# Picks per attention chunk 5, 5, 5, 4 instead of 5, 5, 5, 5, and VectorE's long attention instructions with one operand in PSUM

**Profiler page.** How to read it: one execution, slowest core, us unless ns; L and a number is a source line. 1 busy time by engine, 2 the same in 40 slices (tenths; PEclk the granted TensorE clock), 3 DMA queues, 4 the chain that set the end, 5 groups by cost and what they waited for, 6 DMA issues and landing times.

```text
span 14850.7 us, 206681 instructions
## 1 busy us (share of the span) xinstructions
PE 12498.7 (84%) x55055; PEld 10547.9 (71%) x55055; DVE 8387.8 (56%) x15554; ACT 8083.5 (54%) x11412; POOL 9578.6 (64%) x9608
## 2 busy tenths in 40 slices
PE   3999999995699999999299999999749999899984
PEld 2887788874588787888288888888636666666663
DVE  5555555554355555555255555555536666666665
ACT  3666666663466666666166666666425555555552
POOL 5666666666666666666666666666666666666664
PEclk6999999997799999999599999999879999999997
DMA  2333333332222222222122222222223333333331
GB/s 85 81 80 83 83 80 82 81 80 56 48 48 50 49 48 48 50 48 48 34 47 47 49 48 49 49 48 48 43 74 92 92 90 92 92 92 92 92 90 49
DMA packets 875718, 979.36 MB, mean 66 GB/s; under 512 B 332167, under 2 KB 654133, under 8 KB 875381
## 3 DMA queue, kind: packets, MB, share of 16 engines
q1 hardware_dynamic: 539524, 728.33, 18.0%
q0 software_dynamic: 307888, 198.91, 9.3%
q10 hardware_dynamic: 28224, 51.21, 0.9%
HBM read 624.17 MB, written 353.40 MB: 66 GB/s over the span
## 4 chain that ended last, share of the span: by engine, by line
PE 71%; issue 14%; DVE 7%; another core or an unknown queue 5%; POOL 1%; ACT 0%; DVEq 0%; DMA 0%; SPq 0%; ACTq 0%; POOLq 0%
PE bank L932 59%; PE bank L929 11%; DVE u_sb L1721 1%; POOL nodebuf L759 1%; DVE adf L1685 1%; DVE s_b L1711 1%; PE bank L973 1%; DVE xw L1680 1%; DVE xw L1689 1%; PE bank L964 0%; PE xw L964 0%; DVE pc L1698 0%; DVEq L109 0%; ACT x_nm L1017 0%
## 5 line engine op out<-in xcount | busy, mean ns | idle before, releaser
L932 PE MATMUL bank<-tab,oh 128*128 128x448 f32 x35280 | 8153.7, 375 | 753.5 <-issue 740.9
L828 POOL DMA_INDIRECT g<-table,idx x6435 | 6565.6, 1020 | 3276.9 <-issue 1821.8
L932 PEld LDWEIGHTS bank<-tab,oh 128*128 128x128 f32 x35280 | 6783.9, 193 | 1736.2 <-issue 1091.5
L1107 ACT ACTIVATE oh<-nodebuf 128x896 fp32r<-128x896 bf16 x2940 | 2662.0, 944 | 3803.2 <-remote 2185.3
L1595 DVE TENSOR_REDUCE g<-bank 128x32 f32<-128x480 f32 x2940 | 1828.5, 650 | 3882.1 <-remote 2242.8
L1100 ACT ACTIVATE nodebuf<-nodebuf,key_at 128x640 bf16<-128x640 f16 (+1 forms) x5488 | 3890.4, 789 | 30.3 <-DMA nodebuf<-keys_g 3.7
L828 POOL DMA_INDIRECT g<-tablex,idx x2341 | 2208.6, 943 | 1470.0 <-issue 703.5
L932 PE MATMUL bank<-tab,oh_x 128*128 128x448 f32 x9408 | 2168.2, 381 | 25.3 <-issue 24.8
L932 PEld LDWEIGHTS bank<-tab,oh_x 128*128 128x128 f32 x9408 | 1864.6, 198 | 223.5 <-issue 35.8
L929 PE MATMUL bank<-tab,oh 128*128 128x480 f32 x5880 | 1835.8, 392 | 204.0 <-issue 164.8
L929 PEld LDWEIGHTS bank<-tab,oh 128*128 128x128 f32 x5880 | 1139.4, 194 | 355.3 <-issue 221.1
(11 more groups left out here) (298 smaller groups left out, 6935.1 us busy)
## 6 DMA issues: line engine op xcount, KB each, us to landing
state<-o_sb SPq DMA_DIRECT2D x585, 288.0 KB
g<-table,idx POOLq DMA_INDIRECT x6435
auxx<-wide SPq DMA_DIRECT2D x97, 1056.0 KB
xd_in<-auxx SPq DMA_DIRECT2D x194, 512.0 KB
nodebuf<-keys_g SPq DMA_DIRECT2D x588, 160.0 KB
nodebuf<-keys_g SPq DMA_DIRECT2D x588, 150.0 KB
xe_t<-in_edge_attr SPq DMA_DIRECT2D x196, 256.0 KB
vmax<-o_sb ACTq DMA_DIRECT2D x194, 256.0 KB
```

Of the source, the lines that this page charges most:

```text
L828: eng.indirect_dma_start(o, None, t[:, :], bass.IndirectOffsetOnAxis(ap=idx[k][:, j:j + 1], axis=0)).then_inc(e_g[k][j // (W // 2)], 16)
L932: last = eng.matmul(o[:, 0:FR], hot[:, b, at], tab[:, a, b * FR:(b + 1) * FR], start=False, stop=(b == LB - 1 and a == 1))
L1107: eng.activation(hot[:, :, at], far[:, :, at], ACT.Relu, scale=-2.0, bias=1.0).then_inc(E["oh"], 1)
```

**Old kernel.**

| | before |
|---|---|
| median of 3 runs | 14856.04 us (14847.35 to 14863.92) |
| profiled execution | 14852.51 us, span 14850.7 us |
| mean granted TensorE clock | 0.922 |
| TensorE matmul busy | 12498.7 us, 84% |
| TensorE weight load busy | 10547.9 us, 71% |
| GpSimd busy | 9578.6 us, 64% |
| VectorE busy | 8387.8 us, 56% |
| ScalarE busy | 8083.5 us, 54% |

**Reference program.**

```python
def _gat(x, src, dst, W, att_s, att_d, bias, heads, ch, slope):      # three times
    h = (x @ W.T).reshape(n, heads, ch)
    a_s, a_d = (h * att_s[None]).sum(-1), (h * att_d[None]).sum(-1)
    logits = leaky_relu(a_s[src] + a_d[dst], slope)
    ex = exp(logits - segment_max(logits, dst)[dst])
    alpha = ex / (segment_sum(ex, dst)[dst] + 1e-16)
    return segment_sum(alpha[:, :, None] * h[src], dst).reshape(n, heads * ch) + bias
...
x = layernorm(x + gat(elu(gat(elu(gat(x))))))
e_feat = concatenate([x[src], x[dst], edge_attr])                    # the edge MLP
v = relu(e_feat @ W1 + b1) @ W2 + b2
x = layernorm(x + maximum(segment_max(v, dst), x))
```

**Modification.**

`PICKS` becomes (5, 5, 5, 4): in every fourth chunk TensorE picks four columns and GpSimd gathers twelve. One-hot slot and bank now both go by the number of the pick within its chunk, and what last used a slot is found by the new function `used`, so the fifth slot and bank rest in the fourth chunk, and after that chunk the others are used again after four picks. In PSUM one bank and the two banks of `xw` become `wide3`, three banks in a row; it holds the scan's input `XS` (single now, no longer two buffers in SBUF) and a copy of the attention row, `ATT`. The weights that ScalarE wrote into `XS` go to a small SBUF buffer `WT` and are moved into `XS` by VectorE, one more instruction a chunk. Copies that were tensor_tensor max of a tile with itself become tensor_reduce over one element.

```diff
--- before.py
+++ after.py
@@ -54,12 +54,12 @@
 HALF = NC // 2
 ROUND = float(3 * 2 ** 22)
 SEL = 4
-PICKS = (5, 5, 5, 5)
+PICKS = (5, 5, 5, 4)
 SA = max(PICKS)
 AHEAD = [sum(PICKS[:k]) for k in range(NB)]
 GROUP = sum(PICKS)
 RING = 5
-assert GROUP % RING == 0 and len(PICKS) == NB
+assert SA == RING and len(PICKS) == NB
 ES = N_EDGES // P
 PART_G = {8: 1, 10: 2, 12: 3, 14: 4}
 PART_X = {7: 1, 10: 2, 13: 3}
@@ -95,6 +95,12 @@
 def nth(layer, i, k, c):
 
     return i * GROUP + (layer * NI * GROUP + AHEAD[k] + c)
+
+
+def used(layer, i, k, c):
+
+    kp = max(x for x in range(k - NB, k) if PICKS[x % NB] > c)
+    return nth(layer, i - (kp < 0), kp % NB, c + 1)
 
 
 def nth_x(x, c):
@@ -258,7 +264,7 @@
             return at0 - n
 
         ad_all = gat[:, carve(2 * NC * W):at0].rearrange("p (c j h) -> p c j h", c=NC, h=2)
-        XS = [carve(SRL) for b in range(2)]
+        WT = [carve(2 * W) for b in range(2)]
         PCF = [carve(SRL) for b in range(2)]
         SO = [carve(SRL) for b in range(2)]
         T1 = carve(W * F)
@@ -330,13 +336,17 @@
         sel_v = [(pc, h_sb[0], h_sb[1], r_sb[0], r_sb[1])[t // 5] for t in range(KT)]
         tdx = g + xd_in + [view(dm_t, 0, [[HID, W], [1, HID]])]
 
-        bank = [ctx.enter_context(nc.psum_tensor(f"bank{k}", [P, 512], fp32)) for k in range(6)]
-        xw = ctx.enter_context(nc.psum_tensor("xw", [P, 2, 512], fp32))
+        bank = [ctx.enter_context(nc.psum_tensor(f"bank{k}", [P, 512], fp32)) for k in range(5)]
+        wide3 = ctx.enter_context(nc.psum_tensor("wide3", [P, 3, 512], fp32))
+        bank.append(wide3[:, 0, :])
+        XW = 512
+        XS, ATT = 0, SRL
+        assert ATT + F <= 2 * 512
 
         p_r = bank[0:2]
         p_join = bank[5]
-        p_hid, p_v = (bank[2][:, :], xw[:, 1, :]), bank[3]
-        p_xd = xw[:, 0, :]
+        p_hid, p_v = (bank[2][:, :], wide3[:, 2, :]), bank[3]
+        p_xd = wide3[:, 1, :]
         p_t, p_n = bank[0], bank[1:5]
         p_sel = [bank[4], bank[5], bank[2]]
         p_start, p_next = bank[5][:, 0:NT], bank[5][0:P - 1, P:P + 2]
@@ -350,7 +360,7 @@
         q_row = [sem(f"q_row{k}") for k in range(KT)]
 
         E = {n: sem("e_" + n) for n in (
-            "logit", "dif", "exp", "sc", "mul", "s", "ts", "fill", "st0", "st1",
+            "logit", "dif", "exp", "sc", "w", "mul", "s", "ts", "fill", "st0", "st1",
             "href", "hi", "lo", "lk0", "lk1", "far", "oh", "sel", "red")}
         q_idx = [sem(f"q_idx{k}") for k in range(NB)]
         q_ad = [sem(f"q_ad{q}") for q in range(NPIECE)]
@@ -934,8 +944,7 @@
 
             def picks(layer, i, k):
                 for c in range(PICKS[k]):
-                    done = nth(layer, i, k, c + 1)
-                    pick(bank[(AHEAD[k] + c) % RING][:, 0:FB], oh, c, done, done - RING)
+                    pick(bank[c][:, 0:FB], oh, c, nth(layer, i, k, c + 1), used(layer, i, k, c))
 
             for layer in range(3):
                 if layer:
@@ -963,7 +972,7 @@
                     need(eng, M["rel"], v * 2 + (h - 1))
                     eng.matmul(p_hid[h][:, 0:cols(v)], w_hid[:, h, :], xe_t[b][:, 0:cols(v)], start=True, stop=False)
                     need(eng, M["rt"], v + 1)
-                    o = view(bank[2], 0, [[w, SQ], [1, SEL]]) if h == 0 else view(xw, L, [[w, SQ], [1, SEL]])
+                    o = view(bank[2], 0, [[w, SQ], [1, SEL]]) if h == 0 else view(wide3, XW + L, [[w, SQ], [1, SEL]])
                     eng.matmul(o, w_src[:, h, :], x_turn[b].rearrange("p (s j) -> p s j", j=SEL), start=False, stop=True).then_inc(M["phid"], 1)
 
             def back(v):
@@ -1120,15 +1129,13 @@
 
                 def hots(i, k):
                     for c in range(PICKS[k]):
-                        kp = (k - 1) % NB
-                        same = min(c + 1, PICKS[kp])
-                        one_hot(oh, c, i * NB + (layer * NC + k + 1), nth(layer, i - (k == 0), kp, same))
+                        one_hot(oh, c, i * NB + (layer * NC + k + 1), used(layer, i, k, c))
 
                 def exps(i, k):
                     n, b = i * NB + (layer * NC + k), k % 2
                     need(eng, E["dif"], n + 1)
                     need(eng, E["s"], n - 1)
-                    eng.activation(view(gat, XS[b] + (HF - 1) * SL + 1, [[HF * SL, 2], [1, W]]),
+                    eng.activation(view(gat, WT[b], [[W, 2], [1, W]]),
                                    view(gat, DIF[b], [[W, 2], [1, W]]), ACT.Exp).then_inc(E["exp"], 1)
                     eng.activation(view(gat, PCF[b] + 1, [[HF * SL, 2], [SL, HF], [1, W]]),
                                    view(gat, DIF[b] + 2 * W, [[W, 2], [0, HF], [1, W]]), ACT.Exp).then_inc(E["exp"], 1)
@@ -1315,7 +1322,7 @@
             link(v_.tensor_scalar(rows_below[:, :], rows_below[:, :], 0.5, SAMPLES / 2 - 1, ALU.mult, ALU.add))
             link(v_.tensor_scalar(rows_below[:, :], rows_below[:, :], 0.0, float(L), ALU.max, ALU.mult))
             eng.wait_ge(S["acc"], 1)
-            v_.tensor_tensor(view(start_nm, 0, [[BLK, NBLK], [1, BLK]]), view(bank[5], 0, [[BLK, NBLK], [1, BLK]]),
+            v_.tensor_tensor(view(start_nm, 0, [[BLK, NBLK], [1, BLK]]), view(wide3, 0, [[BLK, NBLK], [1, BLK]]),
                              view(rows_below, 0, [[1, NBLK], [0, BLK]]), ALU.add).then_inc(S["start"], 1)
             eng.wait_ge(S["start"], 1)
             v_.tensor_copy(end_nm[:, 0:NT - 1], start_nm[:, 1:NT])
@@ -1567,6 +1574,9 @@
                 def at(off, dims):
                     return view(gat, off, dims)
 
+                def xs(off, dims):
+                    return view(wide3, off, dims)
+
                 def fill(q):
                     a, b = q * PIECE, min(ES, (q + 1) * PIECE)
                     eng.wait_ge(q_ad[q], 16 * (layer + 1))
@@ -1585,6 +1595,7 @@
                     v_.memset(at(LM, [[SL, 2]]), -BIG)
                     v_.memset(at(SO[1] + W, [[SL, SR]]), 0.0)
                     v_.memset(at(2 * ES, [[1, 2 * (NC * W - ES)]]), 0.0)
+                    v_.tensor_copy(xs(ATT, [[1, F]]), att_row[layer][:, :])
                     v_.memset(at(MB[1] + W, [[SL, 2]]), 0.0).then_inc(S["new"], 1)
                     eng.wait_ge(S["new"], layer + 1)
 
@@ -1592,7 +1603,7 @@
                     for c in range(a, min(b, PICKS[k])):
                         done = nth(layer, i, k, c + 1)
                         need(eng, E["sel"], done)
-                        v_.tensor_reduce(view(g[k], c * F, [[1, F]]), view(bank[(AHEAD[k] + c) % RING], 0, [[1, F], [F, TB]]), AX.X, ALU.max)\
+                        v_.tensor_reduce(view(g[k], c * F, [[1, F]]), view(bank[c], 0, [[1, F], [F, TB]]), AX.X, ALU.max)\
                           .then_inc(E["red"], 1)
 
                 def logits(i, k):
@@ -1602,11 +1613,11 @@
                     need(eng, E["red"], nth(layer, i, k, PICKS[k]))
                     for h in range(2):
                         eng.wait_ge(e_g[k][h], gathered(layer, i, k, h))
-                    v_.tensor_tensor(at(T1, [[F, W], [1, F]]), view(g[k], 0, [[F, W], [1, F]]), view(att_row[layer], 0, [[0, W], [1, F]]), ALU.mult)\
+                    v_.tensor_tensor(at(T1, [[F, W], [1, F]]), view(g[k], 0, [[F, W], [1, F]]), xs(ATT, [[0, W], [1, F]]), ALU.mult)\
                       .then_inc(E["logit"], 1)
                     r_v, ad_v = (r_all[:, v * W:(v + 1) * W], ad_all[:, v, :, :].rearrange("p j h -> p h j")) if isinstance(v, int) else \
                         (r_all[:, bass.ds(v * W, W)], ad_all[:, bass.ds(v, 1), :, :].rearrange("p c j h -> p (c h) j"))
-                    v_.tensor_tensor(at(RC[b] + 1, [[1, W]]), r_v, r_v, ALU.max).then_inc(E["logit"], 1)
+                    v_.tensor_reduce(at(RC[b] + 1, [[1, W]]), r_v.rearrange("p (j o) -> p j o", o=1), AX.X, ALU.max).then_inc(E["logit"], 1)
                     need(eng, E["logit"], n * 8 + 2)
                     heads = 2 if layer < 2 else 1
                     v_.tensor_reduce(at(AS, [[1, heads * W]]), at(T1, [[F // heads, heads * W], [1, F // heads]]), AX.X, ALU.add).then_inc(E["logit"], 1)
@@ -1629,18 +1640,20 @@
                 def sums(i, k):
                     v, b = i * NB + k, k % 2
                     n = i * NB + (layer * NC + k)
-                    v_.tensor_tensor(at(XS[b], [[SL, SR]]), at(SO[1 - b] + W, [[SL, SR]]), at(SO[1 - b] + W, [[SL, SR]]), ALU.max).then_inc(E["sc"], 1)
+                    v_.tensor_reduce(xs(XS, [[SL, SR]]), at(SO[1 - b] + W, [[SL, SR], [1, 1]]), AX.X, ALU.max).then_inc(E["sc"], 1)
                     need(eng, E["exp"], n * 2 + 2)
-                    v_.tensor_tensor(at(XS[b] + 1, [[HF * SL, 2], [SL, F // 2], [1, W]]), view(g[k], 0, [[F // 2, 2], [1, F // 2], [F, W]]),
-                                     at(XS[b] + (HF - 1) * SL + 1, [[HF * SL, 2], [0, F // 2], [1, W]]), ALU.mult).then_inc(E["mul"], 1)
+                    v_.tensor_reduce(xs(XS + (HF - 1) * SL + 1, [[HF * SL, 2], [1, W]]), at(WT[b], [[W, 2], [1, W], [1, 1]]), AX.X, ALU.max).then_inc(E["w"], 1)
```

(17 more changed lines are left out.)

**Predicted.** TensorE's matmuls were taken to bound the attention layers; 147 removed picks would save 425 to 509 us, taken as 445, with nothing put down for gathers or VectorE, giving 14411 us, 3.0% faster, range 14330 to 14530 us.

**After the run.** New time over old: 1.0082, so slower.

The changed kernel takes 14980.8 us (14968.59 to 14990.06, 8 runs) against 14860.8 us for the kernel before (8 runs), a ratio of 1.0082 with a 95% interval of 1.0071 to 1.0093: it is 0.8% slower. Its profiled execution took 14959.62 us with a span of 14957.8 us.

A forecast was written before the change was run, and what follows sets the result against it.

The forecast's parts named there:

- TensorE's matmuls bound the layers: Three attention layers, 10180 us: TensorE sets their time, matmuls filling about 89% of each window, VectorE 55%, GpSimd 66%.
- pauses of the loop's own: TensorE's pauses inside picks: part should stay, as each loop iteration has its own, so 445 us saved, not 509.
- a pick less saves its 2.89 to 3.46 us, 445 us in all: Attention layers: removing 147 picks saves at least 425 us at 2.89 us each, at most 509 at 3.46; 445 taken.
- the 69.3 us: Attention loop: length taken for an iteration before the change, expected to fall by 3.0 to about 66 us.
- the twelfth gather fits beside TensorE: GpSimd in the attention layers: 45 gathers take 58 us of an iteration of about 66 us, so no time is added.
- VectorE's operands are worth nothing to speak of: VectorE's multiply, scan and copies shorten or stay, gathers gain a little; neither engine sets the end, so nothing was put down.
- The strongest way to a slower kernel: Attention layers: shorter hand-over and twelve gathers make TensorE wait, clock 0.89 not 0.95: kernel 14999 us; chance of slower 0.04.
- The wait at the hand-over: After the four-pick chunk, slots are wanted after 11.6 us, reductions take 0.65 us; should hold, but the slower case has TensorE waiting.

**Why the prediction was wrong.**

The prediction was 14411 us, 3.0% faster; the change is 0.8% slower, 14980.8 against 14860.8 us. The main cause: the time of the attention layers goes by how many gathers GpSimd makes in them and hardly by how many picks TensorE makes, because dense gathers hold TensorE up. With the operands in PSUM alone the kernel is at 0.9977 of its time before; with one pick in twenty left out as well it is at 0.9968; with the gather that replaces the pick, which is the whole change, it is at 1.0082. The 147 additional gathers cost 1.1%, and the 147 picks gave 0.1%.

- **That TensorE's matmuls bound the layers.** The prediction read this from matmuls that fill 89% of each window and from VectorE and GpSimd waiting for picks. The waits are real, but TensorE was itself late: it pauses in the middle of picks, where no instruction waits for a semaphore, and loses 9.2 us in each iteration of the loop (four chunks, 66.7 us) before and 12.9 us after. With half of the gathers left out, in a single run, these pauses went altogether, TensorE was busy for 1000.00 of 1000 us at a granted clock of 1.00, and the kernel took 13077.2 us. This is the step that failed, and the others hang on it. The prediction had seen the pauses, took them for pauses of the loop's own, and asked for no cause.
- **That a pick less saves its 2.89 to 3.46 us, 445 us in all.** An undisturbed pick's length is right (19 picks of 2.88 us fill the 54.7 us of an iteration without pauses), but its price is not its length. With 44 gathers an iteration, leaving one pick in twenty out moved the ratio to the kernel before from 0.9977 to 0.9968, inside the uncertainty; with 45 gathers from 1.0129 to 1.0082, 70 us on 14850 us or 0.5 us a pick. The time came back as pauses: with 44 gathers 9.0 us are lost in an iteration with twenty picks and 12.3 us with nineteen. In the second kernel, as in the change, about 9 us of them lie in the one chunk behind the chunk of four picks, while five picks in every chunk spread them evenly. Whether that place, with its shorter hand-over and GpSimd's waits, takes back what the pick gave was not separated from TensorE's work being no limit. The 3.46 us, and the 69.3 us that the prediction took for an iteration, were too long besides: their windows reach a little over the layers and hold the slow first iteration of each (89 to 112 us), and an iteration inside the loop takes 66.7 us.
- **That the twelfth gather fits beside TensorE.** The prediction summed 45 gathers to 58 us, found that below 66 us, and called them free. One more gather in an iteration raised the ratio from 0.9977 to 1.0129 with twenty picks and from 0.9968 to 1.0082 with nineteen: 226 and 169 us on 14850 us, or 1.54 and 1.15 us for each of the 147, near a gather's interval of 1.25 us. GpSimd's idle time was not room for another gather: beside the 0.30 us between gathers it is waiting for picks that the pauses have made late. The price goes with the number of gathers and not with their length, as 7% shorter gathers gained next to nothing.
- **That VectorE's operands are worth nothing to speak of.** Nearly right. Alone they give a ratio of 0.9977 (0.9966 to 0.9988), and on top of the new picks they take the 1.0127 down to 1.0082. VectorE's own instructions hardly got shorter: the long copy took 1152 ns as tensor_tensor and 1142 ns as tensor_reduce in the same stretch of the second layer, the scan 1362 and 1358 ns. The gathers did, from 1018 to 944 ns. The Trainium skill, GPSIMD Engine Reference, section Key points, says that GpSimd shares its SBUF interfaces with VectorE, with contention for VectorE's instructions with two SBUF inputs; the trace agrees by these 1018 and 944 ns. The gain ended as waiting: gathers and GpSimd's waits for picks together are 818.8 us in 1000 us before and 818.4 us after.
- **The strongest way to a slower kernel** was put at 14999 us, by a shorter hand-over after four picks, the twelve gathers and a lower clock. The time is close, which is in part luck, as the sum had only the clock in it. Of its parts the gather is seen, by its price above. The clock is seen too: the granted clock inside the second layer is 0.97 before and 0.93 after, and matmuls that follow each other more slowly, nearly all at its lower level, lose 2.3 us an iteration in place of 1.7 us. The wait at the hand-over is not: less than 1 us an iteration stands in front of the first matmuls of picks, and the kernel with nineteen picks, the same hand-over and 44 gathers is at 0.9968. What the prediction had wrong here was the chance, 0.04.

Breaks between the gathers change the form of the pauses more than their sum. Three memsets of 0.33 us a chunk on GpSimd, pure extra work, made the changed kernel 0.9% faster (1.0082 to 0.9996). The time lost fell only from 12.9 to 12.5 us an iteration, but in shorter pieces, and the granted clock rose from 0.93 to 0.98 in 1000 us of the second layer.

What stays open is by what way the gathers hold TensorE up. The likeliest reading is that its instructions come late: both its weight loads and its matmuls come singly, SyncE's instructions spread out at such moments too (its four transfers of keys in 6.34 us, against 1.7 us in the kernel with half the gathers), and nothing that they wait for is in the trace. The Trainium skill, Runtime: NRT & Kernel Launch, section Instruction fetch mechanics, says that each engine's sequencer fetches its instructions block by block over a DMA queue of its own while it executes, at a cost that it calls mostly hidden. That fits only if gathers make such a fetch slow; the fetches in the loop are in no record here, so it was not shown, nor which part of a gather is in their way. The same section says that a taken branch outside the fetched window stalls the engine. The loop's branch is in the kernel with half the gathers too, where an iteration has no pause, so it is not the cause by itself; together with dense gathers it is not excluded, as the change loses 9.4 of its 12.9 us in the chunk right behind the branch, though the kernel before loses only 2.1 of its 9.2 us there.

Dense gathers alone do not suffice either. In the MLP pass of the kernel before GpSimd issues nearly as many gathers (0.64 a us, against 0.66 in the layers) beside picks of the same 14 matmuls, and TensorE loses 0.16 us inside a pick there, against 0.46 us in the layers. TensorE has fewer instructions there, 3.65 matmuls a us against 4.2, which would go with the reading above but does not show it.

**What to carry to other kernels.**

When an engine has idle time put down to "issue" in the middle of a run of instructions without a wait, its own work may not be what bounds it, and its busy share does not say what a piece of that work is worth; ask first which other engine's activity goes with the pauses, and take half of that activity away to see. Waits of the other engine for this one are then no sign of slack: here one more gather cost about its full interval. Where two engines share a job, here picks on TensorE against gathers on GpSimd, measure both directions of a shift, one more and one less on each engine alone, and do not go by which one waits.

**What the hardware showed.**

- With gathers by indirect DMA every 1.25 us on GpSimd, TensorE pauses in the middle of runs of matmuls that wait for nothing: in the kernel before 9.2 us of 66.7 us per iteration are lost, and none with half the gathers. Breaks on GpSimd (0.33 us memsets) left 12.5 of 12.9 us lost, but in pieces of 0.79 us in place of 1.38 us, and the kernel was 0.9% faster.
- While TensorE is held up, its weight loads often start 0.7, 1.4, 2.1 or 2.8 us apart in the traces, against 0.20 us otherwise.
- An operand in PSUM left VectorE's scan and multiply nearly at their length (1362 and 1358 ns, 1114 and 1112 ns) but shortened GpSimd's gathers beside them by 7%.
